# Decoder layer on one core: the first pair of key heads by eight plain products, the head work a pair later, the second value tile in another bank

## What was changed

Pair 0 of the keys is formed by plain products: 4 blocks (2 heads x 2 halves of the tokens) of 12 matmuls, straight from the context and from the whole weights, whose two parts lie in `kf`, a buffer that was empty until the third stage. The results are copied out of PSUM by ScalarE (`k0_copy`), where they needed no sums. The seven-product form begins at pair 1 and its banks and counters are numbered by q = p - 1. On ScalarE all four context pieces are split at once, then come the first sums, pair 0's weights and the second squares; on VectorE the second squares' low parts stand ahead of the low parts of the second sums. All head work stands one pair later. Behind the keys, `values(0)` comes ahead of `project(0)`, and `values(1)` goes to bank 1. Some semaphores are merged to make room for three new ones.

```diff
+        def k0_weights(i):
+            return kf[:, i * PIECE:(i + 1) * PIECE]
...
-        def product_bank(p, block):
-            return banks[(BLOCKS * p + block) % 4]
+        def product_bank(q, block):
+            return banks[(BLOCKS * q + block) % 4]
...
SyncE
+            def k_consumed(p):
+                if p == 0:
+                    sp.wait_ge(s_k0_lo, 1)
+                else:
+                    sp.wait_ge(s_ks_plo, 3 * p)
+                    sp.wait_ge(s_ks_vlo, 4 * p)
...
             for p in range(PAIRS - 1):
-                for i in (C22, C11, C21, C12):
+                for i in (C22, C11, C21, C12) if p else range(4):
                     store_block(p, i)
...
GpSimd
-            k_sums(0)
-            k_weights_lo(0, A11, 1)
-            k_weights_lo(0, A12, 2)
-            k_last_sum(0)
-            k_weights_lo(0, A22, 3)
-            for p in range(PAIRS):
+            k_sums(1)
+            k_weights_lo(1, A11)
+            k_weights_lo(1, A12)
+            k_last_sum(1)
+            k_weights_lo(1, A22)
+            for p in range(1, PAIRS):
                 k_pair_pool(p)
...
ScalarE
+            def k0_hi():
+                pc = k_piece(0)
+                act.wait_ge(s_landed[pc % SLOTS], 16 * (pc // SLOTS + 1))
+                copy_hi(k0_weights(0), raw[:, pc % SLOTS]).then_inc(s_k0_hi, 1)
+
+            def k0_copy(i):
+                act.wait_ge(s_k0_mm, i + 1)
+                if i == C22:
+                    act.wait_ge(s_tt_lo, 8)
+                a.activation(staged[i], banks[i], ACT.Copy).then_inc(s_c[i], 1)
...
-            ctx_hi(0)
-            ctx_hi(1)
+            for n in range(CTX_PIECES):
+                ctx_hi(n)
             t_hi(0)
-            ctx_hi(2)
-            ctx_hi(3)
-            t_hi(1)
-            for block in range(BLOCKS):
-                k_weights_hi(0, block)
-            for tile in range(HB):
-                lag0(tile)
-                mirror(tile)
+            k0_hi()
             for j in range(4):
                 square(1, j)
-            for p in range(PAIRS):
+            t_hi(1)
+            k0_copy(C11)
+            for block in (A11, S2, S3, S1):
+                k_weights_hi(1, block)
+            k0_copy(C21)
+            for block in (A12, A22, S4):
+                k_weights_hi(1, block)
+            lag0(0)
+            mirror(0)
+            lag0(1)
+            mirror(1)
+            k0_copy(C12)
+            lag0(2)
+            mirror(2)
+            lag0(3)
+            mirror(3)
+            k0_copy(C22)
+            for p in range(1, PAIRS):
                 k_pair_act(p)
...
+            hi_of(s_v_mm, s_v_hi, 1, value_dst(0, 0), psV[:, :].rearrange("p (b n) -> p b n", b=2))
             hi_of(s_q_mm, s_q_hi, 1, qk[0][:, 0], psQ[:, :])
             k_hi(0, 0, 0)
-            hi_of(s_v_mm, s_v_hi, 1, value_dst(0, 0), psV[:, :].rearrange("p (b n) -> p b n", b=2))
-            hi_of(s_v_mm, s_v_hi, 2, value_dst(0, 1), psV[:, :].rearrange("p (b n) -> p b n", b=2))
+            hi_of(s_v_mm, s_v_hi, 2, value_dst(0, 1), banks[1].rearrange("p (b n) -> p b n", b=2))
...
VectorE
             t_sums(0)
             t_low(0)
+            dve.wait_ge(s_k0_hi, 1)
+            lo_part(k0_weights(1), raw[:, k_piece(0) % SLOTS], k0_weights(0)).then_inc(s_k0_lo, 1)
             t_sums(1)
+            for j in range(4):
+                square_lo(1, j)
             t_low(1)
             for block in (S2, S3, S1, S4):
-                k_weights_lo(0, block)
-            top(0)
-            top(1)
-            top(2)
-            top(3)
-            for j in range(4):
-                square_lo(1, j)
-            for p in range(PAIRS):
+                k_weights_lo(1, block)
+            for tile in range(HB):
+                top(tile)
+            for p in range(1, PAIRS):
                 k_pair_dve(p)
...
TensorE
+            def k0_block(i):
+                if i == 0:
+                    pe.wait_ge(s_k0_lo, 1)
+                    pe.wait_ge(s_cx_lo, CTX_PIECES)
+                pe.wait_ge(s_sq_lo, 4 + i + 1)
+                hp, hf = i % 2, i // 2
+                for c in range(DC):
+                    n = hp * HALF + c * P
+                    last = mm3(banks[i][:, :], lambda k: k0_weights(k)[:, n:n + P],
+                               lambda k: cx[k][:, c, hf * HALF:(hf + 1) * HALF], c == 0, c == DC - 1)
+                last.then_inc(s_k0_mm, 1)
...
             def values(m, g, first_tile, i):
                 if i == 0:
                     pe.wait_ge(s_wv_lo, g + 1)
-                    if due(m):
+                    if isinstance(m, int) and m < 3:
+                        pe.wait_ge(*((s_c[C21], PAIRS), (s_tu4, PAIRS - 1), (s_v_lo, 1))[m])
+                    else:
                         pe.wait_ge(s_v_lo, m)
-                    else:
-                        pe.wait_ge(s_c[C12], PAIRS)
+                bank = banks[1] if isinstance(m, int) and m == 1 else psV
...
             dft(1)
-            for p in range(PAIRS):
+            for i in range(4):
+                k0_block(i)
+            for p in range(1, PAIRS):
                 k_pair_pe(p)
-                if p == 0:
+                if p == 1:
                     count_general(0)
-                if p == 1:
+                if p == 2:
                     for tile in range(HB, B):
                         corr(tile)
-                if p == 3:
+                if p == 4:
                     count_general(1)
-                if p in (5, 7, 9, 11):
+                if p in (6, 8, 10, 12):
+                    transposes(p - 6)
                     transposes(p - 5)
-                    transposes(p - 4)
-            project(0, 0, 0)
             values(0, 0, 0, 0)
             values(0, 0, 0, 1)
+            project(0, 0, 0)
             values(1, 0, 2, 0)
             values(1, 0, 2, 1)
             scores(0)
```

More of the change, by code:

```diff
@@ L172, in build @@
         s_x_landed = [sem(f"x_landed{i}") for i in range(2)]
-        s_mask_landed = sem("mask_landed")
-        s_lnw_landed = sem("lnw_landed")
+        s_mask_lnw = sem("mask_lnw")
         s_far_ready = sem("far_ready")
@@ L195, in build @@
         s_lag0 = sem("lag0")
-        s_others = sem("others")
+        s_k0_hi = sem("k0_hi")
+        s_k0_lo = sem("k0_lo")
+        s_k0_mm = sem("k0_mm")
         s_nonzero = sem("nonzero")
@@ L270, in build @@
         s_w_sum = sem("w_sum")
-        s_w_stats_a = sem("w_stats_a")
-        s_w_stats_b = sem("w_stats_b")
+        s_w_stats = sem("w_stats")
         s_w_rstd = sem("w_rstd")
@@ L458, in slot_free @@
                 else:
-                    p = old - K0_PIECE
-                    sp.wait_ge(s_ks_plo, 3 * p + 3)
-                    sp.wait_ge(s_ks_vlo, 4 * p + 4)
+                    k_consumed(old - K0_PIECE)
             def load(piece, src):
@@ L502, in load_block @@
                 if is_first(g):
+                    sp.wait_ge(s_k0_mm, 4)
                     sp.wait_ge(s_kst[j], 16)
@@ L519, in load_wo @@
                 if is_first(g):
-                    sp.wait_ge(s_ks_plo, 3 * 14 + 3)
-                    sp.wait_ge(s_ks_vlo, 4 * 14 + 4)
+                    k_consumed(PAIRS - 2)
                 else:
@@ L531, in _ @@
                 elif p == 12:
-                    sp.wait_ge(s_ks_plo, 3 * 12 + 3)
-                    sp.wait_ge(s_ks_vlo, 4 * 12 + 4)
+                    k_consumed(12)
                     load_wv(0)
                 elif p == 13:
-                    sp.wait_ge(s_ks_plo, 3 * 13 + 3)
-                    sp.wait_ge(s_ks_vlo, 4 * 13 + 4)
+                    k_consumed(13)
                     load_wq(0)
@@ L567, in load_ffn @@
                 if k == 0:
-                    sp.wait_ge(s_ks_vlo, 4 * PAIRS)
+                    sp.wait_ge(s_ks_plo, 3 * PAIRS - 3)
+                    sp.wait_ge(s_ks_vlo, 4 * PAIRS - 4)
                 elif k == 1:
@@ L626, in weighted_row @@
                 if tile == 0:
-                    pool.wait_ge(s_lnw_landed, 16)
+                    pool.wait_ge(s_mask_lnw, 32)
                 g.tensor_tensor(rows[:, tile % 2], rows[:, tile % 2], lnw[:, :], ALU.mult).then_inc(s_xn_ready, 1)
@@ L666, in k_sums, with k_weights_lo @@
                 pool.wait_ge(s_landed[pc % SLOTS], 16 * (pc // SLOTS + 1))
-                if due(p):
-                    pool.wait_ge(s_ks_vlo, 4 * p - 2)
+                q = p - 1
+                if due(q):
+                    pool.wait_ge(s_ks_vlo, 4 * q - 2)
                 g.tensor_tensor(k_half(p, S3), k_half(p, A11), k_half(p, A21_PLACE), ALU.subtract).then_inc(s_s_sum, 1)
-                pool.wait_ge(s_s_sum, 4 * p + 1)
+                pool.wait_ge(s_s_sum, 4 * q + 1)
                 g.tensor_tensor(k_half(p, S1), k_half(p, A21_PLACE), k_half(p, A22), ALU.add).then_inc(s_s_sum, 1)
-                pool.wait_ge(s_s_sum, 4 * p + 2)
+                pool.wait_ge(s_s_sum, 4 * q + 2)
```

(159 more changed lines are left out.)

14 lines of the change are left out of this document (7 added, 7 removed).

## The program it belongs to

```python
x = _layernorm(x + _L0_attn_ref(x))            # autocorrelation, top 6 lags
...
h_q = (rmsnorm(x) @ w_q.T).reshape(b, lq, H, DH)
h_k = (ctx @ w_k.T).reshape(b, lk, H, DH)       # H = 32, DH = 128, D = 512
h_v = (ctx @ w_v.T).reshape(b, lk, H, DH)
score = einsum('bqhd,bkhd->bhqk', h_q, h_k) + position_bias
attn = einsum('bhqk,bkhd->bqhd', softmax(where(mask, score, -inf)), h_v)
x = _layernorm(x + x + attn.reshape(...) @ w_out.T)
x = _layernorm(x + _L0_ffn_ref(x, ...))
```

## Baseline

| | before |
|---|---|
| median of 3 runs | 1058.89 us (1058.1 to 1059.1) |
| the profiled execution | 1058.91 us |
| its span in the profile | 1056.8 us |
| mean granted TensorE clock | 0.985 |
| TensorE busy | 1014.0 us, 96% |
| VectorE, ScalarE, GpSimd busy | 730.2, 505.9, 481.7 us |

### Profiler output for the unedited kernel

The page is one execution under the profiler, slowest core; times in us unless marked ns, Lnnn a source line. Parts: engine busy times, 40 slices in busy tenths (PEclk is TensorE's granted clock), DMA queues, the critical chain, the costliest instruction groups (busy, mean ns, idle before and its releaser), DMA issues.

```text
span 1056.8 us, 17513 instructions
## 1 busy us (share of the span) xinstructions
PE 1014.0 (96%) x5850; PEld 887.6 (84%) x5850; DVE 730.2 (69%) x1316; ACT 505.9 (48%) x1226; POOL 481.7 (46%) x413
## 2 busy tenths in 40 slices
PE   8599999989999999999999999999999999799995
PEld 8488788878999998989898989898999998578784
DVE  6968776647777777676767676767777777663615
ACT  6545444535455455454454554545545455344251
POOL 2645776436345354363553544535535443443204
PEclk9799999999999999999999999999999999899998
DMA  7433444431221221202112212021121230300011
GB/s 259 139 117 123 150 167 162 173 123 52 91 65 52 79 74 42 92 25 92 62 55 79 66 50 91 26 92 62 54 80 41 75 112 21 110 20 1 0 41 40
DMA packets 39140, 86.07 MB, mean 81 GB/s; under 512 B 5184, under 2 KB 9280, under 8 KB 39104
## 3 DMA queue, kind: packets, MB, share of 16 engines
q1 hardware_dynamic: 39104, 85.62, 24.0%
HBM read 66.73 MB, written 18.87 MB: 81 GB/s over the span
## 4 chain that ended last, share of the span: by engine, by line
PE 85%; DVE 7%; POOL 3%; ACT 2%; issue 2%; DMA 1%; DVEq 0%; SPq 0%; POOLq 0%; ACTq 0%
PE psum L1625 24%; PE psum L1627 24%; PE psum L1626 23%; PE psum L1631 8%; PE psum L1632 3%; PE psum L1781 3%; DMA raw<-in_dft 1%; DVE av_lo L1201 1%; POOL cx_lo L766 1%; DVE smx L1342 1%; DVE mix L1201 0%; POOL mix L606 0%; POOL stat L758 0%; POOL stat L756 0%; ACT smx L1011 0%
## 5 line engine op out<-in xcount | busy, mean ns | idle before, releaser
L606 POOL TENSOR_TENSOR mix<-kf,mix 128x512 fp32r<-128x512 f32 x64 | 113.9, 1780 | 141.6 <-ACT mix L822 141.6
L657 POOL TENSOR_TENSOR smx<-far,bias 128x512 f32<-128x512 f32 x64 | 83.3, 1301 | 178.2 <-DVE smx L1293 175.8
L1625 PE MATMUL psum<-wvq_lo,cx_hi 128*128 128x256 f32 x512 | 149.6, 292 | 2.1 <-DVE av_lo L1201 2.1
L1627 PE MATMUL psum<-wvq_hi,cx_hi 128*128 128x256 f32 x512 | 144.8, 283 | 0.0
L1626 PE MATMUL psum<-wvq_hi,cx_lo 128*128 128x256 f32 x512 | 144.6, 282 | 0.0
L1011 ACT ACTIVATE smx<-smx,nmax 128x128 f32<-128x128 f32 x256 | 99.8, 391 | 82.6 <-DVE nmax L1299 82.6
L822 ACT ACTIVATE av_hi<-psum 128x512 fp32r<-128x512 f32 x140 | 83.9, 599 | 105.2 <-PE psum L1632 67.0
L1625 PE MATMUL psum<-mix,av_hi 128*128 128x512 f32 x256 | 106.0, 414 | 1.0 <-issue 1.0
L1201 DVE TENSOR_TENSOR av_lo<-psum,av_hi 128x512 fp32r<-128x512 f32 x76 | 52.6, 692 | 77.3 <-ACT av_hi L822 77.3
L1625 PE MATMUL psum<-xn_lo,wvq_hi 128*128 128x512 f32 x272 | 106.0, 390 | 0.0
L1627 PE MATMUL psum<-xn_hi,wvq_hi 128*128 128x512 f32 x272 | 105.9, 389 | 0.0
(11 more groups left out here) (214 smaller groups left out, 2707.2 us busy)
## 6 DMA issues: line engine op xcount, KB each, us to landing
kf<-k_blocks SPq DMA_DIRECT2D x64, 256.0 KB, 2.6
raw<-in_wk SPq DMA_DIRECT2D x16, 512.0 KB, 3.6
k_blocks<-far SPq DMA_DIRECT2D x32, 256.0 KB, 2.2
raw<-in_wv SPq DMA_DIRECT2D x16, 512.0 KB, 4.9
raw<-in_wq SPq DMA_DIRECT2D x16, 512.0 KB, 3.8
raw<-in_wo SPq DMA_DIRECT2D x16, 512.0 KB, 3.4
raw<-in_ffn SPq DMA_DIRECT2D x10, 512.0 KB, 3.6
k_blocks<-smx SPq DMA_DIRECT2D x16, 256.0 KB, 2.0
```

What stands on the lines that cost most here:

```text
L606: g.tensor_tensor(dst_lo, src, dst_hi, ALU.subtract).then_inc(s_lo, 1)
L657: nc.gpsimd.tensor_tensor(bm, far[:, HB * hf:HB * hf + HB, :], g_, ALU.add).then_inc(s_bm_ready, 1)
L1625: mm(out, lhs(0), rhs(1), start=first, stop=False)
L1627: return mm(out, lhs(0), rhs(0), start=False, stop=last)
```

## Timing with the edit

The kernel now needs 1.2% less time.

| | before | after |
|---|---|---|
| median | 1058.64 us (4 runs, 1058.1 to 1059.1) | 1045.09 us (4 runs, 1044.87 to 1047.36) |
| span of the profiled execution | 1056.8 us | 1043.3 us |
| mean granted TensorE clock | 0.985 | 0.991 |
| TensorE busy | 1014.0 us | 1013.0 us |

The ratio is 0.9877, with a 95% interval of 0.986 to 0.9894: 13.5 us less, and the two spans differ by 13.5 us as well. TensorE is as busy as before, with six products more; what went is idle time and half-speed time.

A forecast was written before the change was run, and what follows sets the result against it. TensorE was 96% busy, its idle time mostly a 12.9 us wait ahead of the keys. 9 + 1.2 - 1.4 - 1 = 7.8 us, with 1.5 us less at the keys' end, about 9 us in all: 1049.5 us, between 1045.5 and 1054.

The forecast's parts named there:

- the first product at about 41 us, so 9 us of the wait go: Start of pair 0: without the context's sums, TensorE's first product comes at about 41 us, cutting 9 of 12.9 us waiting.
- The four second sums: VectorE ahead of the squares: four sums of about 1.2 us each, counted in the time to the first product.
- at most 2.4 us, may go too: Half-speed stretch after the wait: an earlier start may avoid some of it, at most 2.4 us; 1.2 in the sum.
- The six more products: Pair 0 on TensorE: 48 products for 42, six times 0.23, 1.4 us more.
- may cost 1 us: Pair 0's weights for pair 1 now follow copies that wait for pair 0; this may cost 1 us.
- 1.5 us less, some of which the first softmax may take back: End of the keys: second value tile no longer waits for the first one's low part, 1.5 us less, partly taken back.

## Afterwards

### Why the prediction had the cause right and the gain too small

The forecast was 1049.5 us, between 1045.5 and 1054; the kernel took 1045.09 us, 0.4 us below that range, which is less than the interval of the ratio leaves open (0.986 to 0.9894 of 1058.64 us, so 1043.8 to 1047.4 us). The direction and both places of the gain were named; 9 us were forecast and 13.5 us came. Most terms of the gain were taken too small: the idle time, the half-speed time and the end of the keys; and 1 us was taken off for weights that came in time.

**The main cause of the outcome: TensorE's wait ahead of the key products went from 12.9 to 2.8 us.** Before the change, pair 0's seven products began only when every sum of the context was there and the squares had freed the banks, and VectorE formed the sums and the low parts of the weights' sums, then took four maxima, then formed the squares' low parts. Plain products need none of the sums. Two runs part the two reasons. With the squares moved forward and the seven products kept, the kernel took 1054.03 us, and TensorE still waited 8.1 us, for the low parts of the sums. With the plain products made to wait for these low parts, the changed kernel took 1051.19 us in place of 1045.09. So the order is worth 4.9 us of pair 1's start (62.35 to 57.46 us) and the plain form, in that order, another 6.75 us (57.46 to 50.71 us), though it has 48 products where the other has 42. How the plain form would do with the old order was not tried. A rival to part of the 6.75 us stands open as well. The seven products were held for all the sums, but the first of them reads none: in the run with the squares forward its last input, a low part of the weights, was ready at 41.3 us (GpSimd), and its six matmuls took 2.7 us at half clock. Released then, it would have ended before the sums were ready at 44.95 us. So by an estimate from these rows up to 2.7 us of the 6.75 us could have come from moving one wait, without plain products.

The step that failed, "the first product at about 41 us, so 9 us of the wait go": it came at 39.73 us and 10.0 us went. The four second sums were priced at about 1.2 us each, from a row of the kernel before in which GpSimd was at work. After the change GpSimd waits for the weights of pair 1 until 37.7 us, and three of the four sums took 0.7 us; all four took 3.1 us where 4.8 were forecast. This gave back 1.7 us. Of it 1.2 us went again, because the weights' low part was done at 35.9 us and not at 34.7: the low parts of the first sums ahead of it, beside GpSimd's four splits, ended only at 34.65 us (30.5 us before). The terms as priced add up to 40.15 us, and the rounding up to 41 us was the larger part of the miss.

**The clock**: "at most 2.4 us, may go too", priced at 1.2. The whole of it went. In 39.73 to 50.71 us all 48 products ran at a granted clock of 1.00, 0.229 us each; before, 42 products took from 50.05 to 62.15 us, 12.1 us, where 42 x 0.229 is 9.6: the half clock had cost 2.5 us. The six more products cost 1.4 us as forecast, so pair 0 became 1.1 us shorter where 0.2 us longer was forecast. That the clock hangs on the wait was shown by the run in which the same plain products only wait for the sums' low parts: TensorE idle for 6.3 us, the clock at 0.50 as they begin, and 48 products in 13.0 us. After the 2.8 us of idle time in the changed kernel the clock was still at 1.00. The Trainium skill, TensorE: Matmul & The Clock Gate (What's actually happening), gives 1.2 GHz for the idle and 2.4 GHz for the busy state and knows no state between them; the traces agree, with windows of 0.50 and 1.00 and a value between only in a window in which it changed.

**Pair 1's weights**, "may cost 1 us", cost nothing: the copy of the first of pair 0's four blocks (`k0_copy`) lets ScalarE go on at 43.2 us, and the last low part for pair 1 was done at 49.0 us, 1.7 us before it began.

**The units behind the keys**, "1.5 us less, some of which the first softmax may take back": 2.1 us of the end are theirs. The wait of 1.5 us went, the next one of 0.6 us, which the forecast left out, went too, and the waits around the softmax stayed at 1.0 us. The forecast did not say which of the two edits removes the 1.5 us. With the second value tile back in the old bank and the new order kept, the kernel took 1045.64 us, the wait of 1.5 us did not come back and only the one of 0.6 us did. So the queries, 2.7 us of TensorE between the two value tiles, are enough to cover the first one's two parts. Whether the other bank alone would have been enough too was not tried. With bank and order both undone the kernel took 1049.12 us; 0.9 us of that is a wait that the kernel before did not have.

The sum by the traces: wait 10.0, an earlier end of the transforms ahead of it 0.3 (why is open), pair 0 with the count that stood behind it 1.3, together 11.6 us at the start of pair 1; 11.4 us of them at the end of the keys; and 2.1 us behind it. That is the 13.5 us. The shift of the head work by a pair was not tried by itself. Of the 11.6 us at pair 1, 11.4 us were left at the last pair, and the 0.2 us between them is the count, which now lies behind pair 1. So neither gain nor loss shows in the pairs where the head work lies.

### What to carry to other kernels

An algorithm that saves products but needs sums first can hold TensorE idle in its first round. There the plain form costs its extra products (1.4 us here) and can start while the sums are being formed. Before that, see which products really read the sums: a wait ahead of those alone may already give part of it, which was not tried here. Price a wait with what follows from it: here the 12.9 us of idle time carried another 2.5 us of half-speed products with them, and the 2.8 us that were left carried none. And where a unit waits for the one before it to be copied out of PSUM, independent work between the two can cover the copy without another buffer, as the queries did here.

### What the runs showed of the hardware

A sum of 128x512 on VectorE took from 0.68 to 2.88 us, by what GpSimd did beside it. In the changed kernel it took 2.8 to 2.9 us three times while GpSimd split the context, 0.7 us while GpSimd waited, and 1.21 us beside its short sums. GpSimd in that stretch:

```profile
21.30 10.99 POOL L614 TENSOR_TENSOR cx_lo<-raw,cx_hi 128x1024 fp32r<-128x1024 f32 x4 [19.63 <-ACT cx_hi L832]
37.69 0.74 POOL L678 TENSOR_TENSOR ssum<-raw 128x256 f32<-128x256 f32 x1 [5.41 <-DMA raw<-in_wk]
```

One split is 10.99 / 4 = 2.75 us long, and each of VectorE's sums beside them lasts as long as one split. The Trainium skill, SBUF — State Buffer (SBUF: two separate sides), says that an operation of VectorE with two SBUF inputs and one of GpSimd that reads SBUF exclude each other for a whole instruction; the trace agrees, with 2.8 to 2.9 us beside splits of 2.75 us. So in this kernel VectorE's two-input operations are to be priced by GpSimd's instruction beside them, and that pairing moves when the order does.
